# Rounding and clipping of a quantised input moved together onto GpSimd in a dense stage

### What is the reference?

```
def _act_fake_quant(x, clip_factor):
    scale = jax.nn.sigmoid(clip_factor) * jnp.max(jnp.abs(x)) / QMAX
    return jnp.clip(_ste_round(x / scale), -QMAX - 1.0, QMAX) * scale
...
xq = _act_fake_quant(x, clip_x[0])
gate = jnp.einsum('bsh,ih->bsi', xq, _weight_fake_quant(w_gate))
up = jnp.einsum('bsh,ih->bsi', xq, _weight_fake_quant(w_up))
h = _act_fake_quant(jax.nn.silu(gate) * up, clip_down[0])
return jnp.einsum('bsi,hi->bsh', h, _weight_fake_quant(w_down))
...
x = x + _L0_xattn_ref(_layernorm(x, axis=-1), ctx_1024, ctx_1024, ...)
x = x + _L0_ffn_ref(_layernorm(x, axis=-1), ...)
x = x + _L1_xattn_ref(_layernorm(x, axis=-1), ctx_1024, ctx_1024, ...)
x = x + _L1_ffn_ref(_layernorm(x, axis=-1), ...)
```

### What does the change do?

GpSimd now rounds the input of chunks 1 to 7 with its own tensor_scalar and clips it right after; ScalarE rounds only the two halves of chunk 0. A new semaphore, raised once INV is made, lets ScalarE and GpSimd begin rounding ahead of the making of SWX; ScalarE waits for SWX after its two roundings. GpSimd takes over the wait for the free QX buffer.

```diff
--- before.py
+++ after.py
@@ -1199,7 +1199,8 @@
                 amax_row, amax_top = sem("amax_row_turned"), sem("amax_of_row")
                 amax_bank = bank[6]
                 PAIRS = slice(0, CB // 2), slice(CB // 2, CB)
-                rounded, first_quant, quant = sem("x_rounded"), sem("x_first_quantised"), sem("x_quantised")
+                rounded, first_quant, quant = sem("x_first_rounded"), sem("x_first_quantised"), sem("x_quantised")
+                rounded_here, x_inverse = sem("x_rounded_by_pool"), sem("x_scale_inverted")
                 turned, xq = sem("x_turned"), sem("x_integers")
                 gate_mm, up_mm, silu = sem("gate_mm"), sem("up_mm"), sem("silu_done")
                 hid, hid_last, up_kept = sem("hidden_made"), sem("hidden_last_made"), sem("up_last_kept")
@@ -1279,6 +1280,7 @@
                         row_amax(0)
                         dve.wait_ge(x_all, 1)
                         activation_scale(0, x_scale)
+                        dve.sem_inc(x_inverse, 1)
                         nc.vector.tensor_scalar(SWX[:, :], SW[:, 0:2 * NI], SACT[:, 0:1], None, ALU.mult).then_inc(x_scale, 1)
 
                         for n, pair in enumerate(PAIRS):
@@ -1329,9 +1331,16 @@
 
                     @block.gpsimd
                     def _(pool):
-                        def clip(n):
+                        def quantise(n):
                             if n:
-                                pool.wait_ge(rounded, n + 2)
+                                if n == 1:
+                                    pool.wait_ge(x_inverse, 1)
+                                if n >= 2:
+
+                                    pool.wait_ge(turned, n - 1)
+                                nc.gpsimd.tensor_scalar(QX[:, n % 2], X[:, n * CB:(n + 1) * CB, :], INV[:, 0:1], MAGIC,
+                                                        ALU.mult, ALU.add).then_inc(rounded_here, 1)
+                                pool.wait_ge(rounded_here, n)
                                 nc.gpsimd.tensor_scalar(QX[:, n % 2], QX[:, n % 2], MAGIC + QMAX, MAGIC - QMAX - 1.0,
                                                         ALU.min, ALU.max).then_inc(quant, 1)
 
@@ -1346,7 +1355,7 @@
                             nc.gpsimd.tensor_tensor(hidden_of(n)[0:rows, LAST_TILE, :], UL[0:rows, n % 2, :],
                                                     SL[0:rows, m % RING, :], ALU.mult).then_inc(hid_last, 1)
 
-                        chunks_staged([(0, clip), (MUL, product)])
+                        chunks_staged([(0, quantise), (MUL, product)])
 
                         part_power(pool, ALL, ffn_root)
 
@@ -1409,18 +1418,10 @@
 
                     @block.scalar
                     def _(act):
-                        def round_input(n):
-                            if n >= 2:
-
-                                act.wait_ge(turned, n - 1)
-                            xn = XOWN[:, :, :] if n < OWN else X[:, n * CB:(n + 1) * CB, :]
-                            if n == 0:
-                                nc.scalar.activation(QX[:, 0, PAIRS[0], :], xn[:, PAIRS[0], :], ACT.Copy, bias=MAGIC,
+                        def round_first():
+                            for pair in PAIRS:
+                                nc.scalar.activation(QX[:, 0, pair, :], XOWN[:, pair, :], ACT.Copy, bias=MAGIC,
                                                      scale=INV[:, 0:1]).then_inc(rounded, 1)
-                                nc.scalar.activation(QX[:, 0, PAIRS[1], :], xn[:, PAIRS[1], :], ACT.Copy, bias=MAGIC,
-                                                     scale=INV[:, 0:1]).then_inc(rounded, 1)
-                                return
-                            nc.scalar.activation(QX[:, n % 2], xn, ACT.Copy, bias=MAGIC, scale=INV[:, 0:1]).then_inc(rounded, 1)
 
                         def integers(n):
                             act.wait_ge(turned, n + 1)
@@ -1447,8 +1448,10 @@
 
 
                         nc.scalar.activation(RS[:, 0:1], onesf[:, 0:1], ACT.Silu)
+                        act.wait_ge(x_inverse, 1)
+                        round_first()
                         act.wait_ge(x_scale, 1)
-                        chunks_staged([(0, round_input), (MUL, gate_silu(0, 1)), (TURN, integers), (MUL, gate_silu(2))])
+                        chunks_staged([(MUL, gate_silu(0, 1)), (TURN, integers), (MUL, gate_silu(2))])
                         act.wait_ge(h_scale, 1)
                         for i in range(1, NI):
                             rows = HOWN[0:ROWS[i], i, :]
```

### Where does the old version spend its time?

One profiled execution on the slowest core, in us unless ns is written; L12 is line 12 of the kernel. 1 busy time (PEld: TensorE's weight loads), 2 busy tenths in 40 slices (PEclk: granted clock), 3 DMA queues, 4 the chain that ended last, 5 costly groups with the idle time before them and its releaser, 6 DMA issues. The chain is left out here.

```text
span 294.4 us, 6971 instructions; the slowest of 8 cores (289.9 to 294.4 us)
## 1 busy us (share of the span) xinstructions
PE 266.9 (91%) x2465; PEld 167.7 (57%) x2470; DVE 223.4 (76%) x467; ACT 192.2 (65%) x404; POOL 155.7 (53%) x213
## 2 busy tenths in 40 slices
PE   8689999989999999999998877668799899999995
PEld 8655555656667576665665674226673367644442
DVE  2558789878998989989898674999659415788663
ACT  6135887867788788787777549997222573556653
POOL 8139917218979797897781513555037001207771
PEclk9799999999999999999999999999799999999999
DMA  7747575736283836576420000000003000000000
GB/s 128 190 112 174 145 211 160 153 119 178 66 216 97 210 98 178 163 177 186 111 58 2 2 2 0 1 0 2 1 0 108 3 2 0 3 0 1 2 0 36
DMA packets 26004, 24.27 MB, mean 82 GB/s; under 512 B 4145, under 2 KB 23794, under 8 KB 25970
## 3 DMA queue, kind: packets, MB, share of 16 engines
q1 hardware_dynamic: 21072, 18.91, 24.6%
q0 software_dynamic: 1008, 3.34, 4.6%
q10 hardware_dynamic: 3890, 1.57, 2.3%
HBM read 16.33 MB, written 7.34 MB: 80 GB/s over the span
## 5 line engine op out<-in xcount | busy, mean ns | idle before, releaser
L902 DVE TENSOR_REDUCE M<-PS 128x8 bf16<-128x1024 f32 x72 | 87.3, 1217 | 7.3 <-PE PS L581 6.8
L777 ACT ACTIVATE PT<-PS 128x512 f32<-128x512 f32 x144 | 82.5, 600 | 13.7 <-PE PS L600 12.2
L600 PE MATMUL PS<-QDW,KPB 97*128 97x512 f16 x144 | 54.3, 386 | 3.3 <-DMA QDW<-MT 2.6
L627 PE MATMUL PS<-PT,VR 128*25 128x128 f32 x1152 | 38.9, 274 | 0.1
L1074 PE MATMUL PS<-onesf 128*128 128x128 f32 x254 | 37.4, 300 | 1.4 <-DVE onesf L1062 1.1
L1074 PEld LDWEIGHTS PS<-onesf 128*128 128x128 f32 x254 | 34.1, 211 | 3.6 <-issue 2.3
L627 PEld LDWEIGHTS PS<-PT,VR 128*25 128x25 f32 x1152 | 29.4, 104 | 2.4 <-issue 1.9
L581 PE MATMUL PS<-KD,HL 32*128 32x512 f16 x144 | 28.0, 385 | 1.8 <-ACT HL L753 0.8
L1524 POOL TENSOR_TENSOR HLE<-HE,HH 128x512 f16<-128x512 f32 x15 | 17.3, 1159 | 19.2 <-ACT HH L1640 19.0
L600 PEld LDWEIGHTS PS<-QDW,KPB 97*128 97x128 f16 x144 | 13.4, 97 | 22.4 <-issue 17.0
L438 POOL TENSOR_SCALAR NWT<-STATS 128x4 f32<-128x4 f32 x14 | 2.7, 195 | 43.0 <-DVE KD L881 24.3
(11 more groups left out here) (223 smaller groups left out, 573.3 us busy)
## 6 DMA issues: line engine op xcount, KB each, us to landing
k_scratch<-HL SPq DMA_DIRECT2D x27, 128.0 KB, 3.1
q_scratch<-HL SPq DMA_DIRECT2D x27, 128.0 KB, 3.8
KPB<-k_scratch SPq DMA_DIRECT2D x9, 384.0 KB
QDW<-q_scratch SPq DMA_DIRECT2D x36, 96.0 KB
CX<-in_ctxT SPq DMA_DIRECT2D x9, 256.0 KB, 4.8
X<-in_x SPq DMA_DIRECT2D x6, 256.0 KB, 4.7
w_raw<-in_w POOLq DMA_DIRECT2D x6, 256.0 KB, 5.6
w_raw<-in_w POOLq DMA_DIRECT2D x3, 320.0 KB, 4.5
```

Of the source, the lines that this page charges most:

```text
L600: nc.tensor.matmul(bank[2 + g % 2], KP[u][0:MROW + 1, g, tok], QD[u][0:MROW + 1, g, :, tok], start=first, stop=True).then_inc(st_mm, 1)
L627: ins = nc.tensor.matmul(bank[4][32 * c:32 * c + VS, half * S:(half + 1) * S], values[:, start:start + VS], PT[:, b % 2, n // HG, n % HG * ...
L777: nc.scalar.activation(PT[:, b % 2, g, :], bank[2 + g % 2], ACT.Exp, scale=SCALE).then_inc(exped, 1)
L902: nc.vector.tensor_reduce(M[:, b % 2, 2 * HG * half:2 * HG * (half + 1)], PS[:, at:at + 1024].rearrange("p (h t) -> p h t", t=S), AX.X, AL ...
```

### How long did it take before?

| | us |
|---|---|
| median of 3 runs | 295.68 (293.49 to 322.89) |
| profiled execution, its own time | 296.17 |
| its span, slowest of 8 cores | 294.4 (289.9 to 294.4) |

### What was predicted before the run?

The prediction took ScalarE to bound the dense stage, with VectorE next at 3.03 us a chunk. Gains of 1.1 + 0.75 + 0.2 = about 2.0 us gave a forecast of 293.7 us, range 291.6 to 296.0 us.

### Did it help?

Run time went down by 0.6%.

| | before | after |
|---|---|---|
| median, us (20 runs each) | 295.91 | 294.11 |
| profiled execution, its own time, us | 296.17 | 294.44 |
| its span, slowest core, us | 294.4 | 292.7 |
| dense stage on the eight cores, us | 32.05 to 32.09 | 30.60 to 30.61 |

The ratio is 0.994 with a 95% interval of 0.9921 to 0.996: faster by 0.6%. It leaves out the runs in which a die ran slow, while the medians are of all 20. In the one profiled execution of each kernel it repeats to 0.06 us over the eight cores, where the whole time scatters by 1%, so the experiments are read by it.

A forecast was written before the change was run, and what follows sets the result against it.

The forecast's parts named there:

- ScalarE sets the pace before the change: Dense stage, 180 to 200 us: ScalarE is always busy, 3.28 us per chunk, 0.63 of it a rounding.
- VectorE sets it after, at 3.03 us: Chunk loop: the period falls from 3.30 to VectorE's 3.03 us for four chunk steps, gaining 1.1 us.
- GpSimd holds the pace: Chunk loop: GpSimd's clip 0.61, similar rounding, product 1.27 and some 0.3 us of hand-overs make 2.8 us a chunk.
- The rival, a rounding as slow as the two-tensor product: GpSimd's rounding takes 1.27 us, its chunk 3.45 us; the time ends at about 297 us; no separate chance given.
- The whole wait before the products of chunk 1 (0.75 us) goes: VectorE before chunk 1's products: its 0.75 us wait should vanish, since two roundings leave the path ahead of them.
- The start, 0.2 us sooner: Start of the stage: the first rounding no longer waits for the 0.23 us of SWX, counted as 0.2 us.

### Why the prediction held, and which of its terms were off

The kernel became faster by 0.6% (294.11 us, forecast 293.7 us with a range of 291.6 to 296.0). The main cause of the measured outcome is the one forecast: taking the rounding off ScalarE lets the stage run at VectorE's pace of 3.04 us for a chunk instead of ScalarE's 3.30. With GpSimd's rounding alone and the old wait, the dense stage shortened by 1.31 us; with the early start alone it shortened by 0.20 us; with both by 1.46 us.

- **ScalarE sets the pace before the change: right.** With VectorE's maximum of the third tile cut to 64 columns in the kernel before, the pace stayed at 3.30 us and VectorE only idled longer, 0.64 instead of 0.17 us for a chunk.
- **VectorE sets it after, at 3.03 us: right from chunk 1 on.** The products came every 3.04 us without idle time. With the same maximum cut in the kernel after, the pace fell to 2.69 us, at which ScalarE's silus ended, and the stage from 30.60 to 27.97 us. The 3.03 could be read before the change from the last steps, where ScalarE had no more roundings to do. From the products of chunk 1 to those of chunk 7 the gain was 1.05 us against 1.1 forecast.
- **GpSimd holds the pace: right.** Its chunk takes 0.69 + 0.61 + 1.27 us, 2.72 with the hand-overs (2.8 forecast). The rival, a rounding as slow as the two-tensor product, would have needed 1.27 us; a tensor_scalar with its scale read from SBUF took 0.69, only 0.08 more than one with constants.
- **The whole wait before the products of chunk 1 (0.75 us) goes, as two roundings leave the path: the size was off.** The distance between the products of chunks 0 and 1 fell by 0.62 us, from 3.30 to 2.68. Only one rounding stood between the silus of these two chunks, and at this step VectorE still waits for ScalarE: its products start 0.10 us after the first silu of the chunk has ended, before and after. ScalarE needs 2.69 us for a chunk without its rounding, by the ends of its silus (2.65 forecast, read from starts). The roundings ahead of the first silus cost next to nothing: these silus start 1.11 us after ScalarE begins the integers of chunk 0 (XQ) before the change and 1.08 us after it.
- **The start, 0.2 us sooner: wrong in this combination.** Alone the earlier wait gives exactly that, 0.20 us. But in the full change the first products came 0.22 us later than before, because GpSimd's rounding and clip of chunk 1 now run at the same time as VectorE's two clips of chunk 0. These took 0.375 and 0.67 us instead of 0.294 each, and TensorE's turns and the first silu wait for them. The step that failed is that the roundings were taken off ScalarE and given to GpSimd at no price to VectorE beside it. With GpSimd held back until both clips were done, they took 0.69 us together again, the first products came 5.56 us after the first maximum instead of 5.94, and the stage fell by 0.36 us, to 30.24.

  On this the Trainium skill, page "SBUF — State Buffer", section "Who interferes with whom", states that VectorE shares a pair of SBUF ports with GpSimd, that a tensor_scalar can take the mode that uses it, and that the later of the two is fully blocked until the first is done, while a tensor_reduce never contends. The trace agrees in this: both slowed clips began after a GpSimd instruction and ended 0.15 us behind it, and the reductions beside GpSimd kept their 1.22 and 0.67 us. As 0.15 us is less than the 0.294 of an undisturbed clip, part of a clip's time passes while GpSimd still works; which part, no run here separates.
- **What no term held: 0.37 us behind the stage.** The early start needs one more instruction on VectorE, which raises a semaphore. It shortened the gap between RS, the scales of the second quantisation, and the rounding behind it from 0.74 to 0.37 us, far from where it stands. A spare increment in the kernel before, that nobody waits for, gave the same 0.37 us and left the stage at 32.07 us; GpSimd's rounding without the new instruction left the gap at 0.73. So this part of the gain comes with the extra instruction as such, not with what the change computes or orders. That it acts by moving the later instructions of VectorE's program by one place was my theory; no run tests it against another, and the mechanism stays open.

So the sum of 2.0 us came near the measured 1.8 us partly by luck: the terms of the stage gave 1.46, short by about 0.5, and 0.37 us came from a place that the prediction did not look at. The whole times are too coarse to confirm this split. The interval of the ratio allows 1.2 to 2.3 us, and GpSimd's rounding with the old wait had a ratio of 0.9936, which is 1.9 us, with 1.31 us in the stage and none in the gap behind it.

### What carries over to other kernels?

When one engine sets the pace of a staged loop, read the pace of the next one from the loop's last steps, where the first has already run out of work; that figure, not the freed engine's own, bounds the gain. A step in which the next engine has less to do, as the first one here, still goes at the freed engine's pace (2.69 us). Before giving GpSimd work, look at which VectorE instructions it will run beside: the loop's products and reductions lost nothing, two tensor_scalar clips on the way to the first result lost 0.38 us, and delaying GpSimd until they were done won 0.36 us of the stage back. A difference of a few tenths of a microsecond is read from the distances within a stage, which repeat to 0.06 us here, and a gain that sits outside the changed stage has to be explained or tested before it is counted as the change's.

### What did the runs show of the hardware that I had not expected?

- A standalone semaphore increment on VectorE took 0.37 us out of the way behind the stage: the start-to-start distance of two instructions further on was 0.73 to 0.74 us in every kernel without it (three kernels, 24 cores) and 0.37 to 0.38 us in every kernel with it (five kernels, 40 cores).
- GpSimd's tensor_scalar over 128 x 512 fp32 values takes 0.61 us with constants and 0.69 us with a scale from SBUF, less than its product of two tensors over 96 x 512 values, 1.27 us.
- VectorE's clip of 128 x 256 values, 0.294 us when undisturbed, took 0.67 us when it began 0.1 us after GpSimd's own clip of 0.61 us, and ended 0.15 us behind it.
